# One decoder layer with experts: the step order written out as a list, and the conditional expert tiles nested

**Profile.** The page is one execution under the profiler, slowest core; times in us unless marked ns, Lnnn a source line. Parts: engine busy times, 40 slices in busy tenths (PEclk is TensorE's granted clock), DMA queues, the critical chain, the costliest instruction groups (busy, mean ns, idle before and its releaser), DMA issues.

```text
span 410.6 us, 10430 instructions
## 1 busy us (share of the span) xinstructions
PE 393.3 (96%) x3696; PEld 329.1 (80%) x3696; DVE 270.1 (66%) x931; ACT 238.6 (58%) x810; POOL 130.8 (32%) x258
## 2 busy tenths in 40 slices
PE   8989999999999999999999999999999999999991
PEld 7757887877888878778787788887888898999670
DVE  5487676778677867686776743667678776435421
ACT  0203786599888797988879998666412232332230
POOL 5261022313113123032230311506335536742221
PEclk9999999999999999999999999999899999999997
DMA  6962171610000104300000002970087134499200
GB/s 203 282 159 96 40 196 42 212 51 2 18 24 24 50 0 142 123 2 18 2 3 2 2 2 73 432 316 1 14 353 297 28 134 122 148 395 424 95 28 21
DMA packets 11417, 46.97 MB, mean 114 GB/s; under 512 B 1552, under 2 KB 6128, under 8 KB 9200
## 3 DMA queue, kind: packets, MB, share of 16 engines
q1 hardware_dynamic: 8896, 31.79, 22.5%
q0 software_dynamic: 1920, 12.35, 7.7%
q10 hardware_dynamic: 544, 2.08, 1.8%
HBM read 41.31 MB, written 4.91 MB: 113 GB/s over the span
## 4 chain that ended last, share of the span: by engine, by line
PE 86%; ACT 5%; DVE 5%; issue 2%; POOL 1%; DVEq 0%; ACTq 0%; POOLq 0%
PE bank_pt L754 13%; PE bank_out L595 10%; PE bank_scores L610 7%; PE bank_out L621 7%; PE bank_out L776 7%; PE bank_out L799 6%; PE bank_pt L789 6%; PE bank_scores L738 6%; PE bank_out L581 5%; PE bank_out L588 4%; PE bank_out L650 3%; ACT arena L1337 2%; PE bank_scores L744 2%; ACT arena L1348 2%; PE bank_out L602 1%
## 5 line engine op out<-in xcount | busy, mean ns | idle before, releaser
L1357 ACT ACTIVATE arena<-bank_pt 125x448 f32<-125x448 f32 (+1 forms) x128 | 66.0, 546 | 37.6 <-PE bank_pt L754 36.9
L1337 ACT ACTIVATE arena<-arena,negmaxc 112x375 f32<-112x375 f32 x128 | 76.5, 603 | 11.4 <-DVE negmaxc L1087 11.4
L1087 DVE CUSTOM_DVE_ANT_0 arena<-bank_scores,arena 112x375 f32<-112x375 f32 x128 | 64.9, 541 | 17.0 <-PE bank_scores L744 11.7
L754 PE MATMUL bank_pt<-ident,arena 112*125 112x112 f32 (+1 forms) x512 | 75.0, 276 | 1.1 <-ACT arena L1357 0.9
L754 PEld LDWEIGHTS bank_pt<-ident,arena 112*125 112x125 f32 (+1 forms) x512 | 63.6, 175 | 13.9 <-ACT arena L1357 3.5
L595 PE MATMUL bank_out<-arena 128*112 128x256 f32 (+1 forms) x224 | 56.3, 382 | 0.1
L1443 POOL TENSOR_TENSOR vareps<-meanvar,scal 112x1 f32<-112x1 f32 (+1 forms) x49 | 10.2, 209 | 120.6 <-DVE meanvar L963 110.9
L1348 ACT ACTIVATE arena<-bank_scores,negmaxs 112x112 f32<-112x112 f32 x128 | 43.2, 352 | 2.1 <-DVE negmaxs L1093 1.9
L595 PEld LDWEIGHTS bank_out<-arena 128*112 128x112 f32 (+1 forms) x224 | 37.7, 181 | 7.5 <-issue 1.2
L1396 ACT ACTIVATE arena<-bank_scores,consts 128x128 f32<-128x128 f32 x64 | 18.2, 368 | 39.5 <-PE bank_scores L610 39.5
L610 PE MATMUL bank_scores<-arena 128*128 128x128 f32 x256 | 30.4, 276 | 0.9 <-DVE arena L1259 0.9
(11 more groups left out here) (189 smaller groups left out, 689.1 us busy)
## 6 DMA issues: line engine op xcount, KB each, us to landing
arena<-moe SPq DMA_DIRECT2D x8, 2048.0 KB, 12.9
arena<-ctxT SPq DMA_DIRECT2D x8, 375.0 KB, 3.1
arena<-mask SPq DMA_DIRECT2D x8, 164.1 KB, 3.5
x_slots<-arena SPq DMA_DIRECT2D x8, 130.0 KB, 3.1
arena<-x_slots SPq DMA_DIRECT2D x8, 130.0 KB, 2.4
arena<-weights SPq DMA_DIRECT2D x1, 1024.0 KB, 5.1
arena<-fi SPq DMA_DIRECT2D x1, 1024.0 KB, 6.3
arena<-fo SPq DMA_DIRECT2D x1, 1024.0 KB, 8.3
```

What stands on the lines that cost most here:

```text
L754: last = nc.tensor.transpose(dst[0:kp, j * S:(j + 1) * S], probs[0:S, (n % 2) * HG + j, c * kp:(c + 1) * kp], ident[0:S, 0:S])
L1087: v.tensor_tensor_reduce(out=probsC[0:S, i % (2 * HG)], in0=score_bank[j][0:S, 0:KX], in1=masks[0:S, u % 2], scale=-1.0, scalar=3.0e38, op ...
L1337: a.activation(probsC[0:S, i % (2 * HG)], probsC[0:S, i % (2 * HG)], ACT.Exp, bias=negmax["c"][0:S, u, at:at + 1], scale=-1.0, accum_out=s ...
L1357: a.activation(probsT[0:kp, n % RT, c], pt_bank[PT[stage, i] % RP][0:kp, 0:HG * S], ACT.Copy).then_inc(pt_free, 1)
```

**Starting point.**

| what | value |
|---|---|
| median of the runs | 412.14 us (411.11, 412.14, 990.58) |
| span of the profiled execution | 410.6 us, 10430 instructions |
| TensorE busy | 393.3 us, 96% |
| VectorE, ScalarE, GpSimd busy | 270.1, 238.6, 130.8 us |
| mean granted clock of TensorE | 0.989 |
| HBM read and written | 41.31 and 4.91 MB |

**Computes.**

```python
feats = x.reshape(-1, x.shape[-1])
expert = jnp.argmax(feats @ centroids.T, axis=1)
alpha = sigmoid(sum(feats * centroids[expert]))
out = alpha * y + (1.0 - alpha) * feats
```

**Patch.** Two things are changed.

The due times, lags and corrections are gone. In their place stands one string, `ORDER`, of stage names in order; `cm*3` is three of them. The numbers are counted off. The order is not the old one: of the 658 steps, which are the same, 85 stand at their old place.

The conditions of the further expert tiles, t = 9 to 13, are nested on SyncE, TensorE, VectorE and ScalarE: tile t + 1 lies inside the condition of tile t. The nine tiles that are always there have no condition and keep their interleaving, except that nothing of tile 9 is put between parts of tile 8. Within a further tile the steps now come one after another.

```diff
-FIRST_START = (-1.72, -1.29, 0.07, 1.77, 8.94, 13.57, 13.99, 19.52)
-FIRST = {"aw": -6.4, "aqk": -8.92, "av": -6.28, "as": -8.17, "at": -6.64, "ay": -5.8, "ab": -2.61, "ax": -1.49}
...
-SHIFT = {("zx", 0): 0.03, ("aqk", 0): -0.43, ("aw", 0): -1.13, ("at", 0): 0.09, ("av", 0): 0.46, ("ab", 0): -1.94,
...
+ORDER = (
+    "aqk as aqk at aw as av aqk at av as ay ck ay as at av*2 ab at ay aqk ab ck as ax as av cq ck qk at cm*3 cv cm ck ax cm qk ct cm ct "
+    "cm*2 ab ay cv qk ct cm*2 cv ct*2 cm*2 cq ax qk at ct cm cv ct cm*2 cv cm ct*2 cm cq qk ct cn*2 cm ck ab cm ct pr cm aqk pr ct cv "
...
+    "cm pr cm cx cm sm pv ct*2 cm sqk ct st sb sx qk ct sn sm f1 sx f1 qk sv ct f1*2 cn ct sm f2 pr pv zf qk sn st cy sm cb f2 st qk st sm "
+    "cx zb sn f1 sy pr sqk st pr sb zx qk sm pv*2 f1 sc zn f1 zf qk sy f1 sm zb sx zn f2 sn st sb sm qk zf rk f2 pr qk st sm zx sv st "
...
+    "rk zb zf f1 room rk zn f1 al zb zn zx f2 sc zf rk zx en zb zn sc al ei al rk first*4 tot first*4 ")
...
     order, count = [], {}
-    for _, stage, _ in sorted(due, key=lambda d: d[0]):
-        count[stage] = count.get(stage, -1) + 1
-        order.append((stage, count[stage]))
...
+    for word in ORDER.split():
+        stage, _, times = word.partition("*")
+        for _ in range(int(times or 1)):
+            i = count.get(stage, 0)
+            order.append((stage, i))
+            count[stage] = i + (len(batches_of_aqk(i)) if stage == "aqk" else 1)
...
         def when_used(engine, used, t):
 
-            return engine.If(used > SUBS * (t - E)) if t > E else nullcontext()
+            return engine.If(used > SUBS * (t - E))
...
+            for t in range(1, E + 1):
                 if t == 5:
                     used = parts_used(pe)
...
+                open_tile(t)
+                if t < E:
+                    tile_transposed(t + 1)
+                close_tile(t)
+
+            with ExitStack() as further:
+                for t in range(E + 1, TILES):
+                    further.enter_context(when_used(pe, used, t))
+                    tile_transposed(t)
+                    open_tile(t)
+                    close_tile(t)
...
-            for t in range(TILES + 1):
+            for t in range(E + 2):
                 for j, step in ((t, rows_tile), (t + 1, gain_tile), (t + 2, normalise_tile), (t - 1, finish_tile), (t, add_tile), (t + 1, base_tile)):
                     if t == 5 and step == add_tile:
                         used = parts_used(dve)
-                    if 0 <= j < TILES and not (step == rows_tile and mixed(j) is None):
-                        with when_used(dve, used, j):
-                            step(j)
+                    if 0 <= j <= E and not (step == rows_tile and mixed(j) is None):
+                        step(j)
                 if t == 0:
                     name_parts()
+
+            with ExitStack() as further:
+                for t in range(E + 1, TILES):
+                    further.enter_context(when_used(dve, used, t))
+                    for step in (normalise_tile, gain_tile, base_tile, rows_tile, add_tile, finish_tile):
+                        step(t)
...
+            for j in range(E + 1):
+                hidden_tile(j)
+            used = parts_used(act)
+            with ExitStack() as further:
+                for j in range(E + 1, TILES):
+                    further.enter_context(when_used(act, used, j))
+                    hidden_tile(j)
```

More of the change, by code:

```diff
@@ L3 @@
 from concourse import mybir
-from contextlib import ExitStack, nullcontext
+from contextlib import ExitStack
 F32 = mybir.dt.float32
@@ L41 @@
 RT = 4
-PIECES = [FC * len(batches) * S // 448 for batches, _ in FEED]
+PIECES = [FC * len(batches) * S // 448 for batches in FEED]
 FIRST_PIECE = [sum(PIECES[:q]) for q in range(len(FEED) + 1)]
@@ L215 @@
 SETUP = 18
-EARLY_PIECES = FIRST_PIECE[next(q for q, (batches, _) in enumerate(FEED) if B - LATE in batches)]
+EARLY_PIECES = FIRST_PIECE[next(q for q, batches in enumerate(FEED) if B - LATE in batches)]
 STEPS = steps()
@@ L792, in _ @@
                 elif stage == "f2":
-                    q = next(q for q, (batches, _) in enumerate(FEED) if i in batches)
-                    j = i - FEED[q][0][0]
+                    q = next(q for q, batches in enumerate(FEED) if i in batches)
+                    j = i - FEED[q][0]
                     dst = out_slot(slot)
@@ L844, in _, with hidden_of_rows @@
             used = None
-            for t in range(1, TILES):
-                m, halves_of = mixed(t), [bank[2 * (t % 2) + half] for half in range(2)]
+            def hidden_of_rows(t, half):
+                pe.wait_ge(t_rows_ready, 2 * mixed(t) + half + 1)
+                for f in range(4):
+                    last = nc.tensor.transpose(bank[2 * (t % 2) + half][:, f * 128:(f + 1) * 128],
+                                               hid_rows[:, (4 * half + f) * 128:(4 * half + f + 1) * 128], ident[:, :])
+                last.then_inc(t_hid_full, 1)
@@ new lines, in open_tile @@
+            def open_tile(t):
+                m = mixed(t)
+                if m is None:
+                    pe.wait_ge(moe_in[EXPERT_AT[t]], 16)
+                else:
+                    for k in range(SUBS):
+                        pe.wait_ge(part_in[k], 16 * (m + 1))
+                pe.wait_ge(t_xT_ready, t + 1)
+                if t >= 2:
+                    pe.wait_ge(t_hid_ready, 2 * (t - 1))
+                if m is None:
+                    first_layer(t)
+                else:
+                    w1 = moe_w[:, 0:SUBS, 0:C * F].rearrange("p k (c f) -> p k c f", c=C)
+                    for half in range(2):
+                        for c in range(C):
+                            for k in range(SUBS):
+                                at = slice(SUB * k, SUB * k + SUB)
+                                last = mm(bank[2 * (t % 2) + half][at, :], xsT[:, t % 2, c, at], w1[:, k, c, half * F // 2:(half + 1) * F // 2],
+                                          start=c == 0, stop=c == C - 1)
+                        last.then_inc(t_rows_full, 1)
+                    hidden_of_rows(t, 0)
@@ new lines, in close_tile @@
+            def close_tile(t):
+                if t >= 2:
+                    pe.wait_ge(t_y_added, t - 1)
+                if mixed(t) is None:
+                    second_layer(t)
+                else:
+                    hidden_of_rows(t, 1)
+                    w2 = moe_w[:, 0:SUBS, C * F:].rearrange("p k (f d) -> p k f d", f=FC)
+                    for f in range(FC):
+                        if f % 4 == 0:
+                            pe.wait_ge(t_hid_ready, 2 * t + f // 4 + 1)
+                        for k in range(SUBS):
+                            at = slice(SUB * k, SUB * k + SUB)
+                            last = mm(bank[6 + t % 2][at, 0:D], hidT[:, t % 2, f, at], w2[:, k, f], start=f == 0, stop=f == FC - 1)
+                    last.then_inc(t_y_full, 1)
```

147 lines of the change are left out of this document (27 added, 120 removed), and 73 rows, old and new, of tables (ORDER, SHIFT).

**Forecast.** The prediction took TensorE to bound the kernel, so a new order returns only its waits. End -1.7, start -0.6 and middle -2.0 sum to -4.3 us, from 412.1 to 407.8 us, range 402.8 to 412.8.

**After the run.** New time over old: 0.9694, so faster.

The changed kernel took 400.06 us (median of six runs, 399.32 to 401.49), the kernel before 414.39 us beside it (six runs, 411.11 to 417.11 but for one disturbed run of 990.58 us, which is in no ratio). The ratio is 0.9694, 95% interval [0.966, 0.9727]: faster by 3.1%, 12.6 us. The forecast was 407.8 us with a range of 402.8 to 412.8: the sign was right and the size wrong by a factor of three. The profiled execution after took 399.32 us around a span of 397.6.

The account below looks back on a forecast made before the run.

Parts of the forecast that it names:

- TensorE's far jump: Kernel end: one branch over the five skipped tiles replaces 14, priced at 2.86 us, TensorE ready 6.6 us before GpSimd.
- Part one: Kernel end, nested conditions: GpSimd's drain ends the kernel at 408.7 instead of TensorE at 410.4; -1.7 us net.
- The start: Before the first scores: new stalls at as0 and at0, none before aqk4; idle 2.1 to 1.5 us, -0.6 us.
- The switch: Attention to feed-forward, 283 to 292 us: stalls and half clock left as they are, 0 (-2.0 to +1.7).
- The middle: Attention, 86 to 241 us: more cover between qk and ct means fewer stalls; -2.0 us (-6 to +2).
- the pot: Middle, 86 to 241 us: 2.5 us idle and about 3.3 us in slow transposes, some 6 us winnable.
- a third: Middle: the share of the winnable 6 us that the new order was taken to win, -2.0 us.
- the cover between qk and ct: Middle, groups 8 to 31: TensorE work between a group's qk and first ct rises from 6.5 to 7.5 us.
- what spoke against a gain: Middle: ScalarE busy 133.1 of 155 us, and some qk intervals (16, 19, 26) with more ScalarE than TensorE work.
- Rival 2: Whole order: takes most idle time, middle -6, start -1.2, switch -2.0, to 401.2, half way 402.8 us; chance 0.14.
- Rival 1: Start: first scores 4.1 us later, ScalarE becomes the bound and never recovers it; 414.5 us, chance 0.14.
- rivals 3 and 4: 3: the end does not move, 409.5 us, chance 0.08; 4: order worth nothing, only part one, 410.4 us, 0.16.

Follow-up runs that it names:

- e12: The changed kernel itself, unaltered, run again beside others on the same chip: 399.84 us, ratio 0.9674 to the kernel before.
- e18: The changed kernel itself, unaltered, run again beside two other runs on the same chip: 399.83 us, ratio 0.9696 to the kernel before.
- e1: Old order of steps with the new nested conditions, against the kernel before: 409.94 us, ratio 0.9946.
- e8: Old order, nested conditions, qk of groups 8 to 31 up to 1.9 us of TensorE work earlier: 437.73 us, ratio 1.0641 to the kernel before.
- e6: Old order, nested conditions, ScalarE's copies of transposed probabilities cut to one head of four: 406.62 us, ratio 0.986 to the kernel before.
- e14: Old order, nested conditions, short copies, and cross exponentials on 188 of 375 columns: 405.91 us, ratio 0.9868 to the kernel before.
- e3: Nested conditions, new order up to qk 8 and old order behind it: 408.01 us, ratio 0.9914 to the kernel before.
- e2: New order of steps with the old conditions, against the kernel before: 400.93 us, ratio 0.9724.
- e17: Old order, nested conditions, six pv moved two or three places to stand beside a qk: 416.92 us, ratio 1.0105 to the kernel before.
- e11: Changed kernel with 16 projections moved out from between two transposing steps: 411.13 us, ratio 0.9951 to the kernel before.
- e16: Changed kernel with ten pv moved one place away from their qk: 408.69 us, ratio 0.991 to the kernel before.
- e9: Changed kernel with two list edits, start steps reordered and f1 13 put ahead of zx 4: 400.58 us, ratio 0.9711 to the kernel before.
- e10: Old order, nested conditions, 12 projections moved ahead of steps that waited for a transposing bank: 422.73 us, ratio 1.0213 to the kernel before.
- e13: Old order, nested conditions, four bank-filling steps (st 1, ct 30, pr 10, st 21) moved later: 414.53 us, ratio 1.0075 to the kernel before.

**Why the prediction was wrong in size.**

| step | forecast, us | measured, us |
|---|---|---|
| end of the kernel | -1.7 (-1.6 to -1.9) | -1.8 |
| TensorE's far jump | 2.9, hidden | 3.8, hidden |
| start, idle before the first scores | -0.6 | -0.7 (stalls -1.3) |
| middle (forecast for qk 8 to 32, measured for qk 0 to 39) | -2.0 (-6 to +2) | -8.4 (-6.0 from qk 8 to 32) |
| switch to the feed-forward | 0 (-2.0 to +1.7) | -1.3, the half clock |

**Part one** held in its size: one branch, TensorE's drain at 391.8, GpSimd's drain 0.2 us after its last scatter started (the prediction's sign "about 3.3 us after" was wrong: the drain came 0.2 us after the scatter in the kernel before as well) and 3.52 us long, the span closed 0.2 us behind it. The bound on the jump was wrong, 3.78 against 2.86, and its cover of 5.6 us hid that. The rule weighed there is that of the Trainium skill (Runtime: NRT & Kernel Launch, "Instruction fetch mechanics"), by which a taken branch must fetch its target's page if that lies outside the current two-page window. TensorE's 3.78 us agree with it; VectorE's and ScalarE's branches took 72 and 50 ns and show no fetch, and no trace tells whether their targets lay outside a window.

**The start** held in its sum: the first scores came at 33.65 (34.51 and 34.07 in e12 and e18), against 34 to 35 forecast and 31 before; TensorE stalled 1.24 us before as 0, twice the 0.6 forecast, and 0.58 before at 0 (0.55), and by no more than 0.1 before aqk 4.

**The switch** held too. In the order alone nothing changed there: 10.2 us of stalls in the old order with nested conditions, 10.3 in the new. The 1.3 us against the profile before are its half-clock stretch, which the old order showed in one profile and not in another, and which the changed kernel, by the clocks given with e1, has less often.

**The middle failed**, in three places of its own step. First, the pot: "some 6 us that an order could win" counted idle time (2.5) and slow transposing pieces (3.3), between 86 and 241 us only. The stalls from qk 8 to qk 32 alone were 11.4 us, and 5.8 more lay from qk 0 to 8 and 32 to 39, which the step left out. The new order took 6.0 us of the first, at the very bound of the -6 that was given, and 2.4 us of the second. Second, the share: "a third" rested on the cover between qk and ct, but no first ct waited for its probabilities in either order, and e8, which had as much cover as the new order, lost 28 us. About 3 us of the gain were waits at the transposing banks (e6). The pot also held changes between full and quarter matmuls that I had not seen at all, by the traces 5.1 us at the entries (54 at 0.094) and 4.1 us behind the runs, of which the new order saves 1.2 and 1.5. Third, what spoke against a gain, intervals with more work for ScalarE than for TensorE, is the wrong quantity: e14 took 45 us off ScalarE and left most of the stalls. What counts is what each engine's next instruction waits for.

Rival 2 (the order takes most of the idle time, 401.2 at its full size) was the case that came, with another composition; I gave it 0.14 and cut it short. Its "half way" was also a slip: half way from 407.8 to 401.2 is 404.5, and the 402.8 that became the lower end of the range is three quarters of the way. That the sign was right is partly luck, since the cover that it was argued from did not count. Rival 1 was shown wrong by e3, rivals 3 and 4 by e1 and e2.

**Open.** Of the 8.4 us, 3.1 to 3.5 are bank waits (e6, e14), about 1.2 us is 13 fewer changes of shape at 0.094 us, and some 1.5 us the slower first matmul behind them (4.1 us at 53 places against 2.6 at 37; both priced by the traces and by e17's small gaps, not by a ratio of their own). The remaining 2.2 to 2.6 us are single short waits that no experiment isolated. How much of the measured ratio is a half clock that comes less often stays open too. Why the new order is so even was not tried beyond moving single steps in it: e11 (16 moves) and e16 (10 moves) cost 11 and 9 us, e9 nothing that its spread would show. None of my moves in the old order gained (e8, e10, e13, e17), so I know what spoils an order better than what makes one.

**What to carry to other kernels.**

In a kernel whose engines all walk one list, a step's place is also the place of its eviction on the other engines. Before moving it, read which instruction then stands in front on VectorE and ScalarE, what it waits for, and who is queued behind; price the move by that, not by the TensorE work between two steps. Measure the pot as start-to-start time minus back-to-back work over the whole span, since TensorE's busy share hid three quarters of it. Steps that use a part of the array are cheaper side by side, by 0.15 to 0.18 us a run as read from the traces here, but that is less than one badly placed eviction costs: six such moves in e17 saved 1.0 us of small gaps and cost 7.4 us of longer waits.

**What the hardware showed that I had not expected.**

- A change from full matmuls to ones on 32 rows or 32 columns costs TensorE 94 ns (203 against 109 ns from start to start), at 54 places between qk 0 and qk 39 before the change and at 41 after it. A step behind pv starts 113 ns later when it is a qk than when it is another pv (189 against 76).
- A taken branch over five unrolled tiles costs TensorE's sequencer 3.78 us in the changed kernel and 3.40 to 3.87 in the profiles of all kernels with nested conditions; on VectorE it takes 72 ns.
- GpSimd's drain behind its last scatter takes 3.51 to 3.53 us in 19 of the 20 profiles and 3.62 in one (e2): it sets the end of this kernel now.
- A half-clock stretch of 3.4 us comes in some profiles of one and the same order and not in others. The profiles of the kernel before, e8, e11, e13 and e17 have one each and that of e10 has three; the three of the changed kernel have none. In e8, e10, e11 and e13 it began 0.2 to 1.4 us after a stall of TensorE of 1.5 to 3.0 us had ended, but other stalls of that length (1.85 us at 250.8 in e8) were not followed by one.
